# Attention over 16 heads: side work placed between the fills of a head, and the rows of maxima issued one exponential sooner

**Trace summary.** How to read it: one execution, slowest core, us unless ns; L and a number is a source line. 1 busy time by engine, 2 the same in 40 slices (tenths; PEclk the granted TensorE clock), 3 DMA queues, 4 the chain that set the end, 5 groups by cost and what they waited for, 6 DMA issues and landing times. The chain is left out here.

```text
span 2594.7 us, 45213 instructions
## 1 busy us (share of the span) xinstructions
PE 2247.9 (87%) x15010; PEld 1665.2 (64%) x15010; DVE 1617.8 (62%) x3570; ACT 1315.2 (51%) x2260; POOL 436.6 (17%) x364
## 2 busy tenths in 40 slices
PE   7999999999699998488888888888888883279997
PEld 6766666676588886355555655655666573169896
DVE  4667666766444444776666666666666575755654
ACT  3656565565355554645555555555555552034442
POOL 0000000000011112501111111111110031046663
PEclk8999999999799998799999999999999986589998
DMA  3300000000100000132233233333232148046543
GB/s 111 120 0 0 0 0 0 0 0 0 33 0 0 0 0 19 47 87 77 74 82 77 73 81 78 81 85 85 77 75 75 25 161 272 0 144 131 121 92 33
DMA packets 122975, 156.64 MB, mean 60 GB/s; under 512 B 26896, under 2 KB 104096, under 8 KB 122784
## 3 DMA queue, kind: packets, MB, share of 16 engines
q1 hardware_dynamic: 104480, 129.85, 17.9%
q0 software_dynamic: 14336, 25.44, 5.2%
q10 hardware_dynamic: 4096, 0.53, 0.1%
HBM read 96.26 MB, written 58.98 MB: 60 GB/s over the span
## 5 line engine op out<-in xcount | busy, mean ns | idle before, releaser
L1401 DVE TENSOR_REDUCE at_top<-psum 128x1 f32<-128x512 f32 (+3 forms) x1024 | 458.8, 483 | 287.5 <-PE psum L1125 287.3
L1584 ACT ACTIVATE out_x<-psum 128x512 f32<-128x512 f32 (+1 forms) x768 | 386.4, 531 | 356.8 <-PE psum L1143 354.2
L1141 PE MATMUL psum<-out_x 98*128 98x512 bf16 (+3 forms) x1024 | 281.6, 302 | 24.8 <-DMA out_x<-at_neg_top 15.3
L1123 PE MATMUL psum<-out_x 96*128 96x512 bf16 (+3 forms) x1024 | 280.2, 301 | 9.9 <-DMA out_x<-qk_parts 9.3
L1125 PE MATMUL psum<-at_mask_q,at_ident_b 128*128 128x128 bf16 x1024 | 198.6, 220 | 0.0
L1143 PE MATMUL psum<-at_mask_k,at_ident_b 128*128 128x128 bf16 x1024 | 198.5, 220 | 0.0
L1141 PEld LDWEIGHTS psum<-out_x 98*128 98x128 bf16 x1024 | 99.9, 98 | 115.9 <-ACT out_x L1584 35.7
L1155 PE MATMUL psum<-out_x,at_values 128*32 128x512 f32 (+3 forms) x2048 | 151.8, 437 | 11.9 <-ACT out_x L1584 11.0
L1123 PEld LDWEIGHTS psum<-out_x 96*128 96x128 bf16 x1024 | 100.6, 98 | 63.3 <-issue 9.7
L2385 POOL DMA_INDIRECT out<-ex_result,slot_tokens x64 | 119.0, 1859 | 103.1 <-DVE ex_result L2517 88.5
L1155 PEld LDWEIGHTS psum<-out_x,at_values 128*32 128x32 f32 x2048 | 61.0, 110 | 93.8 <-issue 64.5
(11 more groups left out here) (403 smaller groups left out, 5869.3 us busy)
## 6 DMA issues: line engine op xcount, KB each, us to landing
out_x<-qk_parts SPq DMA_DIRECT2D x128, 192.0 KB
out_x<-qk_parts SPq DMA_DIRECT2D x128, 128.0 KB
qk_parts<-at_q_parts SPq DMA_DIRECT2D x96, 128.0 KB
qk_parts<-at_k_parts SPq DMA_DIRECT2D x96, 128.0 KB
x_residual<-in_x SPq DMA_DIRECT2D x16, 512.0 KB, 3.8
out_x<-qk_parts SPq DMA_DIRECT2D x128, 64.0 KB
token_rows<-ro_h_tok SPq DMA_DIRECT2D x16, 512.0 KB, 3.0
token_rows<-ro_gate_row SPq DMA_DIRECT2D x16, 512.0 KB, 4.1
```

The lines of the kernel that those rows point to most:

```text
L1123: pe.matmul(out, q_stack[0:STACK, h, qt * P:(qt + 1) * P], k_stack[0:STACK, h, 0:w], start=True, stop=True)
L1141: pe.matmul(bank(bk)[:, col:col + w], k_stack[0:STACK + N_SHIFT, h, kt * P:(kt + 1) * P], q_stack[0:STACK + N_SHIFT, h, kt * P:T], start=T ...
L1401: dve.tensor_reduce(top[:, h, qt:qt + 1], bank(MAX_BANK[f])[:, col:col + w], AX.X, ALU.max).then_inc(mxr.sem, 1)
L1584: act.activation(probs[:, slot(h), 512 * f:512 * f + w], bank(f)[:, 0:w], ACT.Exp).then_inc(ex.sem, 1)
```

**Starting point.**

| | us |
|---|---|
| median of the runs | 2603.57 |
| the profiled execution's own time | 2596.58 |
| span of the profile | 2594.7 |
| attention batches, first exponential to last | about 945 (1120.4 to 2064.5) |
| PE matmul busy, whole span | 2247.9 (87%) |
| DVE busy, whole span | 1617.8 (62%) |
| ACT busy, whole span | 1315.2 (51%) |

**Task.**

```python
# h: the modulated layer norm of x; H = 16 heads, HD = 16
qkv = (h @ w_qkv).reshape(Bx, Tx, 3, H, HD)
q, k, v = ...
scores = einsum('bhqd,bhkd->bhqk', q, k) * SCALE          # causal: -inf above the diagonal
q_proj = einsum('bhtd,hd->bht', q[..., :8], head_dirs)
k_proj = einsum('bhtd,hd->bht', k[..., :8], head_dirs)
scores = scores + head_scales[None, :, None, None] * q_proj[..., :, None] * k_proj[..., None, :]
out = einsum('bhqk,bhkd->bhqd', softmax(scores), v)
x = x + gb * (out.reshape(Bx, Tx, Cx) @ w_out)
```

**Patch.** In the diff, `at = (h, f)` is the fill after which a piece of side work stands. Side work of TensorE moves from the ends of heads to fills of their own: the second projection (`pe_qk(1)`) from the end of head 1 to (2, 0), the first half of the values from the end of head 5 to (6, 0), the second half from the end of head 11 to (6, 2), and so on. VectorE's and ScalarE's parts move along, and the banks of some pieces are exchanged. `act_row` moves from after (h, 0) with h % 4 == 2 to after (h, 2) with h % 4 == 1, which is the fill right before. The instructions of a batch are the same pieces as before, in another order, with other waits for the banks.

The diff, cut to its core (the old placements of side work, which the kernel above shows, are left out):

```diff
         MAX0, SIDE_A, MAX2, SIDE_B = 3, 5, 6, 7
-        PV_BANK = (SIDE_A, SIDE_A, SIDE_A, SIDE_B)
-        TOP_BANK = (SIDE_A, SIDE_B, SIDE_A, SIDE_A)
-        O_BANK = SIDE_B
+        PV_BANK = (SIDE_A, SIDE_A, SIDE_B, SIDE_B)
+        TOP_BANK = (SIDE_B, SIDE_B, SIDE_A, SIDE_A)
+        O_BANK = (SIDE_B, SIDE_B, SIDE_A, SIDE_B)
...
             for n in range(TT):
-                last = pe.transpose(bank(O_BANK)[:, n * P:(n + 1) * P], oT[g % 2][:, n * P:(n + 1) * P], ident[:, :])
+                last = pe.transpose(bank(O_BANK[g])[:, n * P:(n + 1) * P], oT[g % 2][:, n * P:(n + 1) * P], ident[:, :])
...
-            pe.wait_ge(*on(b, NG))
...
+                    pe_side(pe, i, h, f, first, last, turn)
+
+        def pe_side(pe, i, h, f, first, last, turn):
+            at = (h, f)
+            if f == 1 and h % GROUP == 1 and not (last and h + GROUP > HEADS):
+                g = h // GROUP
+                if g:
+                    pe.wait_ge(*oe(i, g))
+                else:
+                    pe.wait_ge(*(neg(i, N_SHIFT) if first else oe(i - 1, NG)))
+                pe_turn_max(pe, *((i, g + 1) if g + 1 < NG else (i + 1, 0)))
+            if at == (0, 2) and not last:
+                pe.wait_ge(*hTl(i + 1, DK))
+                pe_qk(pe, 0)
+            if at == (2, 0) and not last:
+                pe.wait_ge(*neg(i, 2 * N_SHIFT))
+                pe_qk(pe, 1)
+            if at in ((2, 2), (3, 2)) and not last:
+                pe.wait_ge(*qr(i + 1, h - 1))
+                pe_qk(pe, h)
+            if at == (5, 2) and not first:
+                pe.wait_ge(*(neg(i, 2 * N_SHIFT) if last else qr(i + 1, 4)))
+                pe_turn_o(pe, i - 1, 3)
+            if at == (6, 0) and not last:
+                pe.wait_ge(*neg(i, 3 * N_SHIFT))
+                pe_values(pe, i + 1, (0,))
+            if at == (6, 2) and not last:
+                pe.wait_ge(*(qr(i + 1, 4) if first else on(i - 1, NG)))
+                pe_values(pe, i + 1, (1,))
+            if at == (7, 0) and not first:
+                pe.wait_ge(*on(i - 1, NG))
+                pe.wait_ge(*(neg(i, 3 * N_SHIFT) if last else ve(i + 1, 1)))
+                pe_turn_tok(pe, i - 1, 0)
+            if at == (7, 2) and not first:
+                if not last:
+                    pe.wait_ge(*ve(i + 1, 2))
+                pe_turn_tok(pe, i - 1, 1)
+            if at == (9, 0):
+                pe.wait_ge(*(ve(i + 1, 2) if first else yl(i - 1, 2)))
+                pe_turn_o(pe, i, 0)
+            if at == (10, 1) and not first:
+                pe.wait_ge(*on(i, 1))
+                pe_out(pe, i - 1, 0)
+            if at == (10, 2) and not first:
+                pe.wait_ge(*neg(i, 4 * N_SHIFT))
+                pe_out(pe, i - 1, 1)
+            if at == (11, 1):
+                pe.wait_ge(*(on(i, 1) if first else dl(i - 1, 1)))
+                pe_turn_o(pe, i, 1)
+            if at == (11, 2) and not first:
+                pe_turn_delta(pe, i - 1, 0)
+            if at == (12, 2) and turn:
+                pe.wait_ge(*(neg(i, 4 * N_SHIFT) if first else xs(i - 1, 1)))
+                pe_turn_ln(pe, i + 2, 1, SIDE_A)
+            if at == (13, 2) and turn:
+                pe.wait_ge(*hTf(i + 2, 1))
+                pe_turn_ln(pe, i + 2, 0, SIDE_A)
+            if at == (14, 0) and not first:
+                pe.wait_ge(*(oe(i, 3) if last else neg(i + 1, N_SHIFT)))
+                pe_turn_delta(pe, i - 1, 1)
+            if at == (14, 2):
+                pe.wait_ge(*(hTf(i + 2, DK) if turn else xs(i - 1, 1)))
+                pe_turn_o(pe, i, 2)
...
             elif h == GROUP:
-                pe.wait_ge(*(neg(i, N_SHIFT) if last else qr(i + 1, 3)))
+                pe.wait_ge(*(on(i - 1, 3) if last else qr(i + 1, 3)))
...
             else:
-                pe.wait_ge(*(neg(i, 4 * N_SHIFT) if first else xs(i - 1, 1)))
+                pe.wait_ge(*on(i, 2))
...
-            pe.wait_ge(*on(b, 3))
+            pe.wait_ge(*xs(b - 1, 2))
...
+            pe.wait_ge(*on(b, NG))
...
+                    dve_side(dve, i, (h, f), first, last, norm)
+
+        def dve_side(dve, i, at, first, last, norm):
+            RESTS, STATS = ((1, 2), (2, 2), (3, 1), (4, 1)), ((5, 0), (5, 2), (6, 1), (6, 2))
+            NORMS, LOWS = ((8, 2), (9, 0), (10, 0), (10, 1)), ((13, 2), (14, 2))
+            if at in RESTS and not last:
+                dve_qk_rest(dve, i + 1, RESTS.index(at))
+            if at in STATS and norm:
+                dve_stats(dve, i + 2, (STATS.index(at),))
+            if at == (6, 0) and not first:
+                dve_normal(dve, i - 1, 3)
+            if at == (7, 0) and norm:
+                dve_moments(dve, i + 2)
+            if at in ((7, 2), (8, 1)) and not first:
+                dve_o_lo(dve, i - 1, (at[0] - 7,))
+            if at in NORMS and norm:
+                dve_norm(dve, i + 2, False, (NORMS.index(at),))
+            if at == (9, 2):
+                dve_normal(dve, i, 0)
+            if at == (11, 2):
+                dve_normal(dve, i, 1)
+            if at == (12, 0) and not first:
+                dve_add(dve, i - 1, 0)
+            if at in LOWS and norm:
+                dve_hT_lo(dve, i + 2, (LOWS.index(at),))
+            if at == (14, 1) and not first:
+                dve_add(dve, i - 1, 1)
+            if at == (15, 0):
+                dve_normal(dve, i, 2)
...
-                    if f == 0 and h % GROUP == 2 and not (last and h + GROUP > HEADS):
+                    if f == 2 and h % GROUP == 1 and not (last and h + GROUP > HEADS):
                         g = h // GROUP
                         act_row(act, *((i, g + 1) if g + 1 < NG else (i + 1, 0)))
...
+                    act_side(act, i, (h, f), first, last, turn)
+
+        def act_side(act, i, at, first, last, turn):
+            PART1, PART2 = ((1, 0), (2, 1), (3, 0), (4, 0)), ((2, 0), (3, 1), (4, 1), (5, 0))
+            if at in PART1 and not last:
+                act_qk(act, i + 1, PART1.index(at))
+            if at in PART2 and not last:
+                act_qk2(act, i + 1, PART2.index(at))
+            if at in ((6, 1), (7, 0)) and not last:
+                act_values(act, i + 1, (at[0] - 6,))
+            if at in ((7, 1), (8, 0)) and not first:
+                act_o_hi(act, i - 1, (at[0] - 7,))
+            if at in ((10, 2), (11, 0)) and not first:
+                act_delta(act, i - 1, at[0] - 10)
+            if at in ((13, 0), (14, 0)) and turn:
+                act_hT(act, i + 2, at[0] - 13, SIDE_A)
+            if at in ((13, 1), (14, 1)) and turn:
+                act_hT_hi(act, i + 2, at[0] - 13)
```

More of the change, by code:

```diff
@@ L1228, in pe_batch @@
                 g = h // GROUP
-                after = (i, g + 1) if g + 1 < NG else (i + 1, 0)
                 for f in range(3):
@@ L1238, in pe_batch @@
                         pe_max(pe, i + 1, h + AHEAD - HEADS, f)
[L1239 to L1292, removed]
@@ L1293, in pe_batch @@
-                if h == 14 and turn:
-                    pe.wait_ge(*hTf(i + 2, 1))
-                    pe_turn_ln(pe, i + 2, 0, SIDE_A)
+                    pe_side(pe, i, h, f, first, last, turn)
[60 more added lines that the diff above has]
+                pe_turn_o(pe, i, 2)
@@ L1423, in dve_normal @@
         def dve_normal(dve, b, g):
-            src = bank(O_BANK).rearrange("p (q h c) -> p q h c", q=TT, h=GROUP)
+            src = bank(O_BANK[g]).rearrange("p (q h c) -> p q h c", q=TT, h=GROUP)
             dve.wait_ge(*otp(b, g + 1))
```

**After the run.** Run time went down by 2.7%.

The changed kernel took 2533.28 us, the median of 4 runs (2530.07 to 2535.42), against 2602.27 us before (four runs now, one more than above): a ratio of 0.9729 (95% interval 0.9702 to 0.9755), or 69 us less. Measured again beside other runs it came to 0.9715 (0.9696 to 0.9734). The profiled execution took 2535.03 us, its span is 2533.2 us.

A forecast was written before the change was run, and what follows sets the result against it. The prediction took TensorE to set the pace of the attention batches, busy 103.64 of 118 us. Waits of 36, 22 and 11 us gone make 69, less 15 for new waits leaves 54: 2549 us, between 2526 and 2590.

The forecast's parts named there:

- five waits of TensorE: TensorE's waits on the negated maxima (31.4 and 8.3), hT (15.9), landing rows (15.3) and kept values (13.9): 84.8 us, 69 counted gone.
- The sooner rows as a term of their own: Rows of maxima issued a fill sooner on ScalarE: counted within 22 us for copies and 11 us for landing.
- The waits on the negated maxima: TensorE's side work asking for the maxima's bank back: standing a fill or more later, 36 of 39.7 us go.
- The landing of the rows: TensorE's 13 waits on rows of maxima: rows land some 1.2 us sooner, so 11 of 15.3 us go.
- The copies on ScalarE: Copies of kept values and hT behind the 1.48 us row issue: moved out of its shadow, 22 of 29.8 us go.
- New waits: Six chains from TensorE over another engine have only three fills each, and rows may wait for negation: 15 us taken off.
- The way to no gain: TensorE waits out ScalarE's 1.48 us issue at 63 rows: 93 us come back, about 2628 us; slower given 0.07.

**Why the prediction was right, and where it was not.**

The forecast was 2549 us, 54 us less than before, within 2526 to 2590; 2533 us were measured, 69 us less.

**The main cause is the placement of the side work, not the sooner rows.** With the new order and the rows of maxima issued where they had been, the kernel took 2525 us, 0.9711 of the time before; set side by side on one chip, 2522 us against 2527 with the full change. The new order includes the exchanged banks and the moved parts of VectorE and ScalarE, which no run separates from TensorE's.

The direction and the mechanism held: TensorE takes its work in order, a wait in front of a piece of side work also holds up the fills behind it, and the change moves those pieces to where what they wait for is done. The share of TensorE's busy time in the attention rose from 88 to 94%, and its waits fell from 113.6 to 60.7 us. With two of the moved pieces (the second projection and the first half of the values) put back by one fill, TensorE's waits on the negated maxima grew by 24.6 us, another wait shrank by 10 to 14, and the time grew by 17 to 20 us. The Trainium skill states the order too (PSUM — Partial Sum Buffer, "Engine vs sequencer instructions"): the queues of ScalarE and VectorE are strict FIFOs, and matmuls start and complete in program order. The trace agrees with that: what a wait in front of one piece cost came out in the total, less what another wait gave back.

**The sum.** The prediction took five waits of TensorE, 84.8 us, and counted 69 of them as gone: 36 on the negated maxima, 22 on copies of ScalarE, 11 on the landing of the rows of maxima, which a DMA writes. It took off 15 for new waits. The five fell by 51 us, 18 less than counted. New waits took 11.2 us, and two waits that the sum did not have gave 13.4. So all listed waits fell by 53 us, near the 54 forecast, but that is luck: a part counted too high was made up by a part that was missing. The other 16 us up to the 69 measured are for the most part 11.5 us by which TensorE's busy time in the attention fell for the same matmuls (830.3 to 818.8 us); their cause is open.

**The sooner rows as a term of their own.** The prediction added 22 us for copies out of the shadow of the issue and 11 us for rows that land sooner to the gain of the order. In the old order these two steps together came out right: with the rows issued sooner and no side work moved, the kernel took 33 us less (0.9873). On top of the new order the issue's new place is worth nothing that can be measured. Of the waits that it shortened in the old order, the one on the kept values (the values of the next batch, copied out of PSUM by ScalarE) is ended by the new order already. The other two do not fall there: the wait on hT (the turned layer norm, copied by ScalarE too), 15.9 to 3.6 us in the old order, is 9.6 us with the rows put back and 12.2 with them sooner; the wait on the landing, 15.3 to 4.0 us in the old order, is 13.1 with them put back and 15.8 with them sooner (12.7 and 11.8 when the two kernels were profiled a second time).

**The waits on the negated maxima, 36 us forecast.** They fell by 33.9 us, from 39.7 to 5.8. But the largest part of it is not all kept: putting the two pieces back by one fill added 24.6 us of these waits and only 17 to 20 us of time, because TensorE, when it is not held up there, waits 10 to 14 us more for the rows of head 8.

**The landing of the rows, 11 of 15.3 us forecast.** This is the step that failed: 15.8 us were left, 11.8 when the changed kernel was profiled a second time. An issue one exponential sooner does shorten the wait by about what was forecast in the old order (15.3 to 4.0 us). In the full change TensorE itself comes to those rows sooner, and part of its gain ends in this wait: with TensorE held up at the two pieces the wait was 1.8 us. So it could not be booked as gone and the gain ahead of it as kept.

**The copies on ScalarE, 22 of 29.8 us forecast.** The wait on the kept values went from 13.9 to nothing, and it did not return with the rows put back. In the new order the second half of the values' product, 12 matmuls, stands between the first half and the turn that waited, and the trace shows that turn 1.4 us behind the end of the copy; no run moved these 12 matmuls by themselves. The wait on hT kept 12.2 of 15.9 us. The step that put this copy out of the shadow was wrong: it still comes right behind the rows' issue and one exponential, in either order of the two.

**New waits, 15 us taken off.** A little high for the two that grew: 4.3 us on the outputs and 6.9 us on the row maxima, 11.2 together. What was left out of the sum is on the other side: 9.9 us of the values' product on the exponentials and 3.5 us on the residual.

**The way to no gain**, that TensorE has to wait out 1.48 us of issue at each of 63 rows, did not come: ScalarE does stand for the issue (75.3 us in front of its exponentials), but TensorE has up to three fills in hand, and its waits on exponentials went down, from 5.8 to 3.8 us in front of the scores.

**What to carry to other kernels.**

In an in-order program, put a piece that takes over a buffer not right behind the step in which another engine lets go of it, but a step later; here two pieces moved by one fill were worth 17 to 20 us of 2600. The gains of two remedies need not add up: 33 us for the sooner rows alone and 72 for the new order alone made 69 to 72 together here. Time each alone before adding their gains, and look whether the next wait on the path (here the rows' landing) takes in what the first one gives. Work that an issuing engine does in order, such as starting a small DMA, holds up whatever stands behind it, so put behind it what nobody is waiting for.

**What the runs showed of the hardware.**

Starting a DMA is not free for the engine that does it: two rows of 4 KB held ScalarE for 1.15 to 1.48 us in the lines shown (0.57 us each in the median), while such a row landed 1.6 us after its issue at the soonest and 1.8 to 2.6 us after it in the median. The Trainium skill (DMA: Bandwidth & Descriptors, "Issuing engines are not separate DMA queues") calls this time on the sequencer usually small relative to the DMA itself; for rows this small it is not, a fifth to a third of the median landing.

The landing of such a row is not a constant. Over the loop of the changed kernel its time from issue to landing was

```profile
DMA to landing us min/median/max: 1.8/2.6/7.4
```

and 1.6/1.8/5.5 in the kernel before. The rows that TensorE waits for are those of head 8, once in each batch of the loop. In one batch (at 1588.73 us of the trace) they were issued 1.9 us after the start of six loads of 64 to 192 KB each on another queue, and TensorE, which waited for them, went on 7.3 us after the issue. In another batch of the same trace (from 1397 us) the rows of head 8 again went out 1.9 us after such loads began, and the rows of the other three groups, for which TensorE did not wait, 7.5 to 8.8 us after. The same section of the Trainium skill states that DMAs of all issuing engines run on the same 16 DMA engines and interleave. By that a row behind such loads would be late; the timing fits, but no run here moved the loads, so this cause is argued and not shown.
